# Sparse cross-attention: score products split over the two row halves of TensorE

**Trace summary.** The page is one execution under the profiler, slowest core; times in us unless marked ns, Lnnn a source line. Parts: engine busy times, 40 slices in busy tenths (PEclk is TensorE's granted clock), DMA queues, the critical chain, the costliest instruction groups (busy, mean ns, idle before and its releaser), DMA issues. The chain is left out here.

```text
span 4893.4 us, 90645 instructions
## 1 busy us (share of the span) xinstructions
PE 4476.2 (91%) x31852; PEld 3480.9 (71%) x31852; DVE 3200.3 (65%) x9752; ACT 2002.0 (41%) x4152; POOL 1820.1 (37%) x2248
## 2 busy tenths in 40 slices
PE   7999869999995999699996999999999887999979
PEld 5666547778884888567765788888888645777856
DVE  5888789987552331278872888888888833444344
ACT  3555347754442331155552434434433342222234
POOL 2222145642553331255440333333333304665523
PEclk9999989999997999899998999999999988999989
DMA  4666512245313222222212010011100082222233
GB/s 115 155 154 150 122 60 78 71 139 157 58 55 68 71 70 70 59 72 68 76 52 79 27 28 28 29 31 33 28 28 24 18 277 96 88 85 85 73 114 106
DMA packets 332894, 391.33 MB, mean 80 GB/s; under 512 B 66485, under 2 KB 301467, under 8 KB 321691
## 3 DMA queue, kind: packets, MB, share of 16 engines
q1 hardware_dynamic: 319130, 360.28, 25.9%
q0 software_dynamic: 13312, 25.25, 2.1%
HBM read 296.33 MB, written 89.10 MB: 79 GB/s over the span
## 5 line engine op out<-in xcount | busy, mean ns | idle before, releaser
L2693 PE MATMUL fa_h<-fa_xnT,fa_w 128*128 128x256 f32 x2048 | 484.8, 382 | 0.0
L2705 PE MATMUL fa_y<-fa_w,fa_hT 128*128 128x256 f32 x2048 | 462.5, 379 | 0.0
L2693 PEld LDWEIGHTS fa_h<-fa_xnT,fa_w 128*128 128x128 f32 x2048 | 379.9, 190 | 81.9 <-issue 27.5
L2705 PEld LDWEIGHTS fa_y<-fa_w,fa_hT 128*128 128x128 f32 x2048 | 386.7, 190 | 65.1 <-issue 15.4
L2568 ACT ACTIVATE fa_hT<-fa_h,fa_b 128x256 f32<-128x256 f32 x512 | 214.5, 469 | 533.7 <-PE fa_h L2693 472.3
L516 DVE TENSOR_REDUCE a_mx<-a_score 128x16 f32<-128x1920 f32 x128 | 276.0, 2157 | 53.8 <-PE a_score L700 53.8
L3086 ACT ACTIVATE m_hT<-m_h,m_b 128x256 f32<-128x256 f32 x256 | 107.3, 470 | 363.2 <-PE m_h L3147 363.2
L1700 PE MATMUL r_h<-r_xnT,r_rw 128*128 128x256 f32 x1024 | 246.9, 389 | 0.0
L2007 ACT ACTIVATE e_hT<-e_h,e_b 128x256 f32<-128x256 f32 x256 | 107.3, 470 | 335.4 <-PE e_h L2061 335.4
L1846 POOL DMA_INDIRECT e_xg<-moe_rows,e_idx x64 | 128.6, 2009 | 307.9 <-issue 262.4
L3147 PE MATMUL m_h<-m_hnT,m_w 128*128 128x256 f32 x1024 | 235.7, 379 | 2.5 <-ACT m_hnT L3076 2.5
(11 more groups left out here) (463 smaller groups left out, 10842.1 us busy)
## 6 DMA issues: line engine op xcount, KB each, us to landing
a_floor<-a_lowest SPq DMA_DIRECT2D x64, 960.0 KB, 8.5
cv_toep<-kernels SPq DMA_DIRECT2D x16, 2048.0 KB, 9.3
x<-a_xo SPq DMA_DIRECT2D x96, 256.0 KB, 4.2
f_xb<-x SPq DMA_DIRECT2D x64, 256.0 KB, 2.8
f_xres<-x SPq DMA_DIRECT2D x64, 256.0 KB, 2.9
a_xb<-x SPq DMA_DIRECT2D x64, 256.0 KB, 3.3
e_w<-in_L_ffn_ew SPq DMA_DIRECT2D x16, 1024.0 KB, 7.5
a_cb<-in_ctx SPq DMA_DIRECT2D x96, 90.0 KB, 2.6
```

Source lines behind the costliest of these rows:

```text
L2693: last = pe.matmul(h_ps[j % 2][:, c, :], w1[:, e, k, f:f + P], xnT[it.p][:, k, :], start=k == 0, stop=k == KD - 1)
L2705: last = pe.matmul(bank[:, t * D:(t + 1) * D], hT[e % 2][:, k, t * P:(t + 1) * P], w2[:, e, k, :], start=k == 0, stop=k == KE - 1)
```

**Starting point.**

- Time, median of 3 runs: 4894.45 us (4890.16 to 4894.87)
- Profiled execution: 4895.16 us, span 4893.4 us
- Busy share of the span: PE 91%, DVE 65%, ACT 41%, POOL 37%
- Stage "fa", 3360 to 3560 us: PE 200.00 of 200.00 us, DVE 174.98, ACT 79.14, POOL 66.79, granted clock 1.00
- Score products L2742: 128 TensorE records: 64 of bank b, 64 of bank a (two for each f32 product), each 566 ns in the median
- Spreading the keys L2295: POOL, 32 times, 986 ns
- Taking the scores out L2463: DVE, twice for an item, 647 ns each
- PE waits, 2760 to 3900 us: 6.4 us for fa_xn, 2.4 issue, 0.7 for fa_xnT, 0.4 (once) for fa_sc
- DVE waits, 2760 to 3900 us: 57.4 us for fa_y L2705, 43.6 for fa_a L2767, 12.2 (26 times, at most 0.5) for the bias product fa_y L2679

**Task.**

```python
H, DH, K_TOP = 4, 32, 32
Q = (x_text @ Wq).reshape(Bb, Tt, H, DH)          # Tt = 256, 128 channels in all
K = (x_vision @ Wk).reshape(Bb, Gg, H, DH)        # Gg = 120
scores = jnp.einsum('bthd,bghd->bhtg', Q, K) / np.sqrt(DH).astype(np.float32)
scores = jnp.where(vision_mask[:, None, None, :], scores, -jnp.inf)
topv, topi = jax.lax.top_k(scores, K_TOP)
probs = jax.nn.softmax(topv, axis=-1)
attn = jnp.zeros_like(scores).at[bi, hi, ti, topi].set(probs)
attn_mean = attn.mean(axis=1)
V = x_vision @ Wv
c_t = jnp.einsum('btg,bgd->btd', attn_mean, V)
...
scale_in, shift_in = jnp.split(c_t @ W_film_in + b_film_in, 2, axis=-1)
x = x * (1.0 + mod_gate * scale_in) + mod_gate * shift_in
```

**Change tried.** The scores of heads 0 and 1 are now a product on partitions 0 to 63 (64 rows of the array), those of heads 2 and 3 one on partitions 64 to 127. The keys are spread for two heads only: `kd` is 128 x (2 x 120), with a mask `pair` that is 1 for even heads in its first column and for odd heads in its second. For each tile the two halves go to two PSUM banks (half 0 to the bank that was b, half 1 to the one that was a), tile 0 in columns 0 to 239, tile 1 in columns 240 to 479. So there are four products of 64 rows x 240 columns for an item in place of two of 128 x 480. `s_done` is given once for an item, after all four. VectorE takes the scores out in four operations of 240 columns in place of two of 480, and `film_values` waits for all of them instead of for the first tile's.

```diff
-    kd = st.sb("kd", [P, NH, SK])
+    kd = st.sb("kd", [P, 2, SK])
...
-    t_ps, g_ps, a_ps, b_ps = (st.ps(n, [P, 512]) for n in ("t", "g", "a", "b"))
+    t_ps, g_ps = (st.ps(n, [P, 512]) for n in ("t", "g"))
+    ba_ps = st.ps("ba", [P, 2, 512])
+    b_ps, a_ps = ba_ps[:, 0, :], ba_ps[:, 1, :]
+    pair = st.sb("pair", [P, 2])
...
+            pool.tensor_tensor(pair[:], const["heads4"][:, 0:2], const["heads4"][:, 2:4], ALU.add).then_inc(padded, 1)
+            pool.wait_ge(padded, 3)
...
             def spread_k(it):
                 pool.wait_ge(k_ready, it.i + 1)
                 if it.reused(1):
-                    pool.wait_ge(s_done, 2 * it.i)
-                pool.tensor_tensor(kd[:], kT[:].unsqueeze(1).to_broadcast([P, NH, SK]),
-                                   const["heads4"][:].unsqueeze(2).to_broadcast([P, NH, SK]), ALU.mult).then_inc(kd_ready, 1)
+                    pool.wait_ge(s_done, it.i)
+                pool.tensor_tensor(kd[:], kT[:].unsqueeze(1).to_broadcast([P, 2, SK]),
+                                   pair[:].unsqueeze(2).to_broadcast([P, 2, SK]), ALU.mult).then_inc(kd_ready, 1)
...
             def take_scores(it):
                 dve.wait_ge(km_ready, it.i + 1)
                 c = Chain(dve, pick, it.i, PICK)
-                for t, bank in ((0, b_ps), (1, a_ps)):
-                    dve.wait_ge(s_done, 2 * it.i + t + 1)
+                dve.wait_ge(s_done, it.i + 1)
+                for t in range(TL):
                     if it.reused(1):
                         dve.wait_ge(kept_exp, 2 * it.i + t - 1)
-                    c.add(dve.scalar_tensor_tensor(sc[t][:], bank[:, 0:NH * SK].rearrange("p (h k) -> p h k", k=SK), (P // NH) ** -0.5,
-                                                   kmf[it.p][:].unsqueeze(1).to_broadcast([P, NH, SK]), ALU.mult, ALU.add))
+                    for half in two:
+                        last = dve.scalar_tensor_tensor(sc[t][:, 2 * half:2 * half + 2, :],
+                                                        ba_ps[:, half, t * 2 * SK:(t + 1) * 2 * SK].rearrange("p (h k) -> p h k", k=SK), (P // NH) ** -0.5,
+                                                        kmf[it.p][:].unsqueeze(1).to_broadcast([P, 2, SK]), ALU.mult, ALU.add)
+                    c.add(last)
...
-                for t, bank in ((0, b_ps), (1, a_ps)):
-                    pe.matmul(bank[:, 0:NH * SK], qT[:, t * P:(t + 1) * P], kd[:].rearrange("p h k -> p (h k)"),
-                              start=True, stop=True).then_inc(s_done, 1)
+                for t in range(TL):
+                    for half in two:
+                        rows = slice(half * P // 2, (half + 1) * P // 2)
+                        last = pe.matmul(ba_ps[:, half, t * 2 * SK:(t + 1) * 2 * SK], qT[rows, t * P:(t + 1) * P],
+                                         kd[rows].rearrange("p h k -> p (h k)"), start=True, stop=True)
+                last.then_inc(s_done, 1)
...
             def film_values(it):
                 if it.followed(1):
-                    pe.wait_ge(pick, PICK * (it.i + 1) + 1)
+                    pe.wait_ge(pick, PICK * (it.i + 1) + TL)
```

More of the change, by code:

```diff
@@ L2145, in adaptive_with_sparse_attention @@
     wvf = st.sb("wvf", [CP, 2, 2 * D])
-    qT, kT, kd = st.sb("qT", [P, S]), st.sb("kT", [P, SK]), st.sb("kd", [P, NH, SK])
+    qT, kT, kd = st.sb("qT", [P, S]), st.sb("kT", [P, SK]), st.sb("kd", [P, 2, SK])
     vf, aT = st.sb("vf", [SK, 2 * D]), st.sb("aT", [SK, S])
@@ L2524, in step @@
                     bank = (a_ps, b_ps)[t]
-                    dve.scalar_tensor_tensor(film[t][:], bank[:], mod[:, 0:1], bf[:], ALU.mult, ALU.add).then_inc(film_ready, 1)
+                    dve.scalar_tensor_tensor(film[t][:], bank, mod[:, 0:1], bf[:], ALU.mult, ALU.add).then_inc(film_ready, 1)
                 return step
@@ L2601, in q_out @@
                 if it.reused(1):
-                    act.wait_ge(s_done, 2 * it.i)
+                    act.wait_ge(s_done, it.i)
                 act.copy(qT[:], a_ps[:, 0:S]).then_inc(q_ready, 1)
@@ L2766, in step @@
                     bank = (a_ps, b_ps)[t]
-                    pe.matmul(bank[:], aT[:, t * P:(t + 1) * P], vf[:], start=True, stop=True).then_inc(f_done, 1)
+                    pe.matmul(bank, aT[:, t * P:(t + 1) * P], vf[:], start=True, stop=True).then_inc(f_done, 1)
                 return step
```

**Effect.** The edit hardly moved the run time (-0.2%).

The changed kernel takes 4881.73 us (median of 8 runs, 4878.09 to 4888.27) where the kernel before takes 4893.39 us (median of 8, 4888.21 to 4897.45): 11.7 us less, ratio 0.998 with a 95% interval of 0.997 to 0.9989. The profiled execution has a span of 4881.6 us.

What follows compares the result with a forecast made beforehand. TensorE was taken to bound the stage, VectorE close behind. Of 0.65 us saved for an item about 0.1 remains after the wait at `film_values`, 0.1 x 32 = 3 us: 4891 us, 8 times in 10 between 4879 and 4899.

Steps and rivals of the forecast that it cites:

- TensorE sets the pace: In this stage TensorE is the limit, busy 200.00 of 200.00 us, with VectorE close behind at 174.98.
- VectorE catches up: Case in which VectorE doesn't hold `film_values` back: up to 21 us won, 4874 us; faster by over 0.2% given 0.21.
- TensorE gives up 0.65 us for an item: At the score products: 1.61 us becomes 0.96, so 0.65 us less for an item, 21 us over 32 items.
- The slot itself: TensorE's time for an item's score products: 8 records of 64 rows at 0.12 us each, 0.96 us instead of 1.61.
- the bad case: No overlap or a 0.2 us array switch, plus `film_values` 0.15 us late: 11 us lost, 4905 us; slower given 0.09.
- `film_values` waits for VectorE: VectorE ends taking scores out at about 3363.5, TensorE goes on at 3363.6: about 0.1 of 0.65 us remains, 3 us.
- GpSimd's spreading gets cheaper too, off the path: GpSimd's spreading of the keys gets shorter, but this was held not to affect the time; no size given.
- VectorE's extra time: Taking the scores out in four operations of 240 columns instead of two of 480: 0.1 to 0.4 us longer.
- The rival that the halves don't overlap for these shapes: Score products on the two halves don't run at once; with `film_values` 0.15 us late, 4905 us; slower given 0.09.

**Why the prediction was right in its range and wrong in two of its steps.**

The cause of the outcome, first. TensorE sets the pace of this stage (busy 200.00 of 200.00 us, before and after). Two products on different row halves of the array run at once: that takes 0.80 us off an item, shown by putting all four products on one half, where the period (the time from one item's scores to the next one's) grew from 38.37 to 39.17 us. Going from full to half array and back puts 0.39 us on: with four products of the same 240 columns on all 128 rows the period was 38.78 us, with all on one half 39.17. The rest, 0.40 us for each of 32 items, is 12.8 us; the stage became 11.9 us shorter (1331.2 to 1319.3) and the kernel 11.7 us faster (4893.39 to 4881.73 us).

The prediction said 4891 us, a gain of 3 us, with 4879 to 4899 as its range and "within 0.2%" as the likeliest outcome. The direction and the range held, but not for the reason given. The 3 us came from one step alone, that TensorE would be held at `film_values` until VectorE was done; the other figure, what TensorE gives up, entered only the case named beside it, that VectorE catches up and up to 21 us are won. That case is the one that came, with 12.8 us in place of 21. The time lies in the range because this case was allowed for, 2.7 us above the lower end; that is no support for the steps.

- **TensorE sets the pace, so what it gives up counts: right.** Cutting GpSimd's spreading to 240 columns in the kernel before, and nothing else, freed 0.40 us of VectorE for an item and left the time at 4891.9 us, ratio 0.9996 (0.9987 to 1.0005).
- **TensorE gives up 0.65 us for an item, 21 us in all: wrong, it is 0.40.** The slot itself was nearly right (0.96 us foreseen from the products of the last stage, 1.01 measured, from 1.61), in part by luck: those sixteen records take 1.92 us where eight pairs of 0.216 us would take 1.73, so 0.2 us of going over was in that figure, spread over sixteen records in place of eight. But the sum had the switch of the array as a risk for the bad case and not as a cost of the likely one, and at some 0.2 us where 0.39 was measured; and a switch shows in the neighbours too: `down(1)` ahead grew from 3.46 to 3.55 us, `up(5)` behind from 1.72 to 1.83. The trace of before had it in plain sight, in this same stage. These are its rows of PE around the `bias` products, which use 4 rows:

```profile
3344.71 2.32 PE L2693 MATMUL fa_h<-fa_xnT,fa_w 128*128 128x256 f32 x10
3346.97 1.13 PE L2679 MATMUL fa_y<-fa_b,fa_wT 4*128 4x256 f32 x4
3348.02 2.00 PE L2693 MATMUL fa_h<-fa_xnT,fa_w 128*128 128x256 f32 x8
3349.85 0.60 PE L2640 MATMUL fa_t<-c_ident,fa_xn 128*128 128x128 f32 x4
```

  Records of 256 columns cost 0.216 us each from start to start. Ten of them should take 2.16 us and take 2.26; the four of `bias` should take 0.86 and take 1.05; the eight behind should take 1.73 and take 1.83. That is 0.1 us at four places, 0.4 us for one visit, the same as for the scores.
- **`film_values` waits for VectorE, and 0.1 us of the gain remains: wrong.** The dependence is real. With GpSimd's operation lengthened to 1.79 us, TensorE waited 0.94 us for the scores to be taken out, and the kernel took 4909.7 us. But in the changed kernel 0.335 us of slack are left. The step that failed is "GpSimd's spreading gets cheaper too, off the path". It isn't off VectorE's path: a VectorE operation of 8 columns ends only when the spreading does, and went from 0.67 to 0.27 us with it. That gave VectorE 0.40 us back, where the four operations in place of two cost it 0.13. With the spreading at its old size in the changed kernel the slack was gone, the period 0.10 us longer, and of the 0.40 us gain 0.30 were left. So the second term that was mis-sized is VectorE's extra time: about 0.28 us in the sum (from 3363.22 to 3363.5), 0.13 measured, the low end of its own 0.1 to 0.4. And TensorE went on 0.05 us behind VectorE, not 0.1. Of the old slack of 0.465 us, 0.465 - 0.13 - 0.05 = about 0.29 us remain, not 0.1.
- **The rival that the halves don't overlap for these shapes: wrong for the change.** Forced to be so, on one half, the kernel took 4904.4 us, against the 4905 us named for this case. That they agree is luck: the 4905 adds 0.2 us for the switch and 0.15 us of waiting for VectorE, where the run had 0.39 us for the switch and no wait, with 0.42 us of slack.

On why VectorE's small operation lasts as long as GpSimd's spreading, the Trainium skill ("SBUF — State Buffer", section "SBUF: two separate sides") says that VectorE and GpSimd share one pair of ports as "an exclusive lock, not a bandwidth split", taken by VectorE's operations with two SBUF inputs against a GpSimd operation that reads SBUF. The traces here agree: the operation with two inputs took 0.27, 0.67 and 1.48 us under spreadings of 0.59, 0.99 and 1.79 us and ended about 22 ns behind each, while a reciprocal with one input took 0.17 us under the same 1.79 us operation.

What stays open: the small shift of the whole time that 0.10 us for an item should make when the spreading keeps its old size in the changed kernel could not be seen in it (4881.35 against 4881.73 us), only in the period and the length of the stage. And which half a record ran on is not in the trace; that is inferred from the run with the products in the order half 0, half 0, half 1, half 1 and from the one with all on one half.

**What to carry to other kernels.**

Splitting a product over row halves of the array paid here by half of its 1.61 us less about 0.4 us for a visit, which is going over to 64-row products and back: 0.80 - 0.40 for four products of 240 columns. So keep 64-row products together, and read the switch from small-row products that the trace already has. Price a change of one engine's work also by what runs beside it on another: look in the timeline for short operations whose duration ends with the longer one's. And give the slack on a wait a number before and after, as here 0.465 and 0.335 us, since it tells whether a gain reaches the end.

**What the runs showed of the hardware.**

- Going over between products of 128 rows and products of fewer rows (64 or 4 here) costs TensorE about 0.1 us at each of four places: ahead of the first record of the other kind and ahead of the second, on the way in and on the way out. In the run with all products on one half the second record starts 307 ns behind the first, the later ones 203 ns apart. At such a place the load of the stationary operand doesn't run ahead: for the scores of the kernel before it started at 3360.02 us, 0.22 ahead of the product at 3360.24; in the changed kernel it starts with the product, at 3392.48, after 0.33 us without a load, and the load for `up(5)` does so at 3393.49:

```profile
3360.02 0.41 PEld L2742 LDWEIGHTS fa_b<-fa_kd,fa_qT 128*128 128x128 f32 x2
```
```profile
3392.48 0.71 PEld L2752 LDWEIGHTS fa_ba<-fa_kd,fa_qT 64*128 64x128 f32 x8 [0.33 <-issue]
3393.49 1.59 PEld L2701 LDWEIGHTS fa_h<-fa_xnT,fa_w 128*128 128x128 f32 x8 [0.30 <-issue]
```
- Products of 96 rows pay nothing of the kind: behind `film_values` (96 rows) in the kernel before, the eight records of `up` take 3365.51 to 3367.24 = 1.73 us, 0.216 each, where behind `bias` (4 rows) they take 1.83.
- Products on different halves need not be neighbours in the program to overlap. In the order half 0, half 0, half 1, half 1 the records still started in pairs, the second 13 ns behind the first (7 ns in the alternating order), and the slot took 1.02 us; on one half alone the second started after 307 ns. So, as far as these starts tell, the first product of the second half began while two products of the first half stood ahead of it. The Trainium skill ("TensorE: Matmul & The Clock Gate", section "Part 3: Packing small matmuls — row/col tiling") has products in strict program order in start and end; these starts don't fit that across different halves, and the measurement decides.
- A product of 64 rows is no cheaper than one of 128 by itself: 203 ns from start to start for 240 columns on one half, 202 ns on all rows.
